# Moving the mask of a weight matrix from GpSimd to VectorE in a fused layernorm kernel

**Profiler page.** How to read it: one execution, slowest core, us unless ns; L and a number is a source line. 1 busy time by engine, 2 the same in 40 slices (tenths; PEclk the granted TensorE clock), 3 DMA queues, 4 the chain that set the end, 5 groups by cost and what they waited for, 6 DMA issues and landing times.

```text
span 1162.1 us, 14431 instructions; the slowest of 8 cores (1158.0 to 1162.1 us)
## 1 busy us (share of the span) xinstructions
PE 1123.1 (97%) x5172; PEld 566.6 (49%) x5172; DVE 761.1 (65%) x540; ACT 444.5 (38%) x378; POOL 366.7 (32%) x388
## 2 busy tenths in 40 slices
PE   4779999999989999999999999999999999999998
PEld 1234444445545555555555555555555555555554
DVE  0003111118997999999998787877878787887811
ACT  0000000004435755746546362635364545445230
POOL 3101111111686823515324141414151423223131
PEclk9979999999999999999999999999999999999999
DMA  8999999999989859476485646555555647372100
GB/s 135 186 179 193 200 183 190 183 179 174 206 196 170 159 142 172 106 158 120 103 158 116 132 100 135 107 120 100 119 113 105 128 91 146 72 161 66 37 19 28
DMA packets 45574, 156.47 MB, mean 135 GB/s; under 512 B 5312, under 2 KB 5312, under 8 KB 37440
## 3 DMA queue, kind: packets, MB, share of 16 engines
q0 software_dynamic: 22176, 113.29, 56.9%
q1 hardware_dynamic: 23328, 42.26, 11.7%
HBM read 245.74 MB, written 16.78 MB: 226 GB/s over the span
## 4 chain that ended last, share of the span: by engine, by line
PE 77%; DMA 12%; POOL 4%; issue 3%; DVE 2%; ACT 1%; POOLq 0%; DVEq 0%; ACTq 0%
PE ps L252 30%; PE ps L248 30%; PE ps L308 13%; DMA w1r<-w_in 8%; DMA WmT<-W_in 4%; POOL WmT L722 2%; PE ps L236 1%; DVE S L368 1%; PE ps L331 1%; ACT w1r L540 1%; PE ps L229 1%; PE ps L293 0%; POOL yb L731 0%; POOL yb L728 0%; POOL aux L739 0%
## 5 line engine op out<-in xcount | busy, mean ns | idle before, releaser
L368 DVE TENSOR_REDUCE S<-w1r 128x128 f32<-128x4096 f32 x80 | 352.6, 4412 | 16.0 <-ACT w1r L540 15.8
L248 PE MATMUL ps<-Ab,w2T 128*128 128x512 bf16 x864 | 327.5, 379 | 0.0
L252 PE MATMUL ps<-WmT,w2T 128*128 128x512 bf16 x864 | 327.5, 379 | 0.0
L308 PE MATMUL ps<-w2T,w1r 128*128 128x512 bf16 x832 | 182.8, 382 | 5.1 <-DMA w1r<-w_in 5.0
L540 ACT ACTIVATE w1r<-xi 128x4096 f32<-128x4096 bf16 x16 | 58.0, 3622 | 309.7 <-DMA xi<-x_in 260.4
L354 DVE TENSOR_TENSOR Ab<-ps,aux 128x512 bf16<-128x512 f32 x32 | 20.1, 684 | 222.4 <-PE ps L308 217.5
L540 ACT ACTIVATE w1r<-w2T 128x4096 f32<-128x4096 bf16 x32 | 115.9, 3623 | 90.7 <-DVE S L368 90.7
L248 PE MATMUL ps<-Ab,xi 128*128 128x512 bf16 x384 | 145.5, 379 | 0.0
L252 PE MATMUL ps<-WmT,xi 128*128 128x512 bf16 x384 | 145.5, 379 | 0.0
L248 PE MATMUL ps<-Ab,w1r 128*128 128x512 bf16 x384 | 145.5, 379 | 0.0
L252 PE MATMUL ps<-WmT,w1r 128*128 128x512 bf16 x384 | 145.5, 379 | 0.0
(11 more groups left out here) (80 smaller groups left out, 1062.8 us busy)
## 6 DMA issues: line engine op xcount, KB each, us to landing
w1r<-w_in POOLq DMA_DIRECT2D x64, 512.0 KB, 22.6
w2T<-x_in POOLq DMA_DIRECT2D x32, 1024.0 KB, 10.6
w1r<-x_in POOLq DMA_DIRECT2D x16, 1024.0 KB, 10.3
aux<-xres_in SPq DMA_DIRECT2D x64, 256.0 KB, 3.8
out_t<-aux SPq DMA_DIRECT2D x64, 256.0 KB, 5.7
xi<-x_in POOLq DMA_DIRECT2D x15, 1024.0 KB, 10.5
aux<-sm_in SPq DMA_DIRECT2D x32, 256.0 KB, 15.7
w2T<-w_in POOLq DMA_DIRECT2D x8, 512.0 KB, 32.6
```

Of the source, the lines that this page charges most:

```text
L248: m = t.matmul(unit_bank(y_unit(i))[:, :], xc(i, c), Ab32[:, c, :], start=(c == 0), stop=(c == SC - 1))
L252: m = t.matmul(unit_bank(f_unit(i))[:, :], xc(i, c), WmT32[:, c, :], start=(c == 0), stop=(c == SC - 1))
L308: i = t.matmul(ps[(b % 2) * 4 + j][:, :], w1s[:, n % 8, dd, j * 128:(j + 1) * 128], w2T32[:, d, :], start=(d == 0), stop=(d == SC - 1))
L368: v.tensor_reduce(dst, src.rearrange("p (h k l) -> p k h l", h=8, l=4), AX.XY, ALU.add).then_inc(read, 1)
```

**Starting point.**

| what | value |
|---|---|
| median of 3 runs | 1166.39 us |
| profiled execution, its own time | 1163.61 us |
| its span, slowest core | 1162.1 us |
| TensorE matmul busy | 1123.1 us (97%) |
| VectorE busy | 761.1 us (65%) |
| ScalarE busy | 444.5 us (38%) |
| GpSimd busy | 366.7 us (32%) |
| HBM read and written | 245.74 MB and 16.78 MB |

**Task.**

```python
# x (2, 4096, 4096); w1, w2, W, mask, sparse_mask (4096, 4096)
xn   = layernorm(x)                                       # over the last axis, no affine
attn = einsum('ds,td->st', w1, w2) * sparse_mask
y    = gelu(einsum('bds,st->bdt', xn, attn) + b2)         # exact gelu
f    = einsum('bsh,oh->bso', xn, W * mask)
out  = x + y + f
```

**Change tried.** GpSimd's 32 multiplications of `WmT` (512 columns each, mask in bf16) become 8 multiplications of 2048 columns on VectorE, which read the mask as bytes. The byte mask is loaded by SyncE's queue, without a cast, into six slots. GpSimd issues all eight loads of W without waiting for masks. VectorE's order is changed around the masks: the sum of x now comes ahead of the sum of squares in the first eight tiles. The sparse mask is loaded as 16 pairs of chunks in three slots in place of 32 single chunks in six, and w_mask counts 8 steps in place of 32.

```diff
@@ tensor_program
-                t.wait_ge(w_mask, c + 1)
+                t.wait_ge(w_mask, c // 4 + 1)
@@ vector_program
-                v.wait_ge(sm_ld[k % 6], 16 * (k // 6 + 1))
+                v.wait_ge(sm_ld[k // 2 % 3], 16 * (k // 6 + 1))
...
+            def mask(q):
+
+                v.wait_ge(W_ld[q], 16)
+                v.wait_ge(fm_ld[q % 6], 16 * (q // 6 + 1))
+                w = WmT[:, q * 2048:(q + 1) * 2048]
+                v.tensor_tensor(w, w, fms[:, q % 6 * 2048:(q % 6 + 1) * 2048],
+                                ALU.mult).then_inc(w_mask, 1)
...
-            x_sums(0)
-            squares_sum(0)
-            for j in range(1, 4):
-                statistics(j)
+            for j in range(4):
+                x_sums(j)
+                squares_sum(j)
+            mask(0)
             group_first(0)
-            statistics(4)
-            statistics(5)
+            mask(1)
+            x_sums(4)
+            mask(2)
+            squares_sum(4)
+            mask(3)
+            x_sums(5)
+            mask(4)
+            squares_sum(5)
+            mask(5)
             group_moments(0)
             group_scales(0)
-            statistics(6)
-            statistics(7)
+            x_sums(6)
+            mask(6)
+            squares_sum(6)
+            mask(7)
+            x_sums(7)
+            squares_sum(7)
             group_first(1)
@@ gpsimd_program
             def w_load(q):
-                if q < 3:
-                    g_.wait_ge(a_ev, 32)
-                else:
-                    g_.wait_ge(w_mask, 4 * (q - 2))
-                g_.dma_start(out=fms[:, (q % 3) * 2048:(q % 3 + 1) * 2048],
-                             in_=fm_in[q, :, :]
-                             ).then_inc(fm_ld[q % 3], 16)
                 g_.dma_start(out=WmT[:, q * 2048:(q + 1) * 2048],
-                             in_=W_in[q, :, :]
-                             ).then_inc(W_ld[q % 3], 16)
-
-            def mask(q):
-                g_.wait_ge(W_ld[q % 3], 16 * (q // 3 + 1))
-                g_.wait_ge(fm_ld[q % 3], 16 * (q // 3 + 1))
-                for k in range(4):
-                    w = WmT32[:, 4 * q + k, :]
-                    at = (q % 3) * 2048 + k * 512
-                    g_.tensor_tensor(w, w, fms[:, at:at + 512], ALU.mult).then_inc(w_mask, 1)
+                             in_=W_in[q, :, :]).then_inc(W_ld[q], 16)
...
             w_load(0)
             w_load(1)
+            x_load(6)
             w_load(2)
-            for q in range(NQ):
-                mask(q)
-                if q + 3 < NQ:
-                    w_load(q + 3)
-                if q == 0:
-                    x_load(6)
-                elif q == 2:
-                    x_load(7)
+            w_load(3)
+            x_load(7)
+            for q in range(4, NQ):
+                w_load(q)
@@ sync_program
-            def mask_load(k):
-                if k >= 6:
-                    sy.wait_ge(a_ev, k - 5)
-                sy.dma_start(out=auxs(k), in_=sm_in[k * 128:(k + 1) * 128, :]
-                             ).then_inc(sm_ld[k % 6], 16)
+            def mask_load(h):
+
+                if h >= 3:
+                    sy.wait_ge(a_ev, 2 * h - 4)
+                at = h % 3 * 2 * TS
+                sy.dma_start(out=aux[:, at:at + 2 * TS], in_=sm_in[h, :, :]
+                             ).then_inc(sm_ld[h % 3], 16)
+
+            def w_mask_load(q):
+                if q >= 6:
+                    sy.wait_ge(w_mask, q - 5)
+                sy.dma_start(out=fms[:, q % 6 * 2048:(q % 6 + 1) * 2048],
+                             in_=fm_in[q, :, :]).then_inc(fm_ld[q % 6], 16)
...
+            sy.wait_ge(x_ld[4], 16)
+            sy.wait_ge(a_ev, 32)
+            for q in range(NQ):
+                w_mask_load(q)
-            for i in range(6):
+            for i in (2, 3, 4, 5, 0, 1):
                 residual_load(i)
```

More of the change, by code:

```diff
@@ L38, in build_program @@
     b2_in = nc.dram_tensor("b2_in", [128, TS], F32, kind="ExternalInput").ap()
-    sm_in = nc.dram_tensor("sm_in", [D, TS], F32, kind="ExternalInput").ap()
+    sm_in = nc.dram_tensor("sm_in", [SC // 2, 128, 2 * TS], F32, kind="ExternalInput").ap()
     W_in = nc.dram_tensor("W_in", [NQ, 128, 2048], F32, kind="ExternalInput").ap()
@@ L87, in build_program @@
         w1_ld = [sem(f"w1_ld{i}") for i in range(8)]
-        sm_ld = [sem(f"sm_ld{i}") for i in range(6)]
+        sm_ld = [sem(f"sm_ld{i}") for i in range(3)]
         x_half = sem("x_half")
         x_ld = [sem(f"x_ld{i}") for i in range(XS)]
-        W_ld = [sem(f"W_ld{i}") for i in range(3)]
-        fm_ld = [sem(f"fm_ld{i}") for i in range(3)]
+        W_ld = [sem(f"W_ld{i}") for i in range(NQ)]
+        fm_ld = [sem(f"fm_ld{i}") for i in range(6)]
         xr_ld = [sem(f"xr_ld{i}") for i in range(6)]
@@ L137, in build_program @@
         w1s = w1r.ap().rearrange("p (s d c) -> p s d c", s=8, c=512)
-        fms = aux.ap().bitcast(BF16)
+        fms = aux.ap().bitcast(U8)
         xsq = w1r.ap()[:, 8192:16384].bitcast(F32)
@@ L801, in sync_program @@
         def sync_program(sy):
-            def mask_load(k):
-                if k >= 6:
-                    sy.wait_ge(a_ev, k - 5)
-                sy.dma_start(out=auxs(k), in_=sm_in[k * 128:(k + 1) * 128, :]
-                             ).then_inc(sm_ld[k % 6], 16)
+            def mask_load(h):
[9 more added lines that the diff above has]
+                             in_=fm_in[q, :, :]).then_inc(fm_ld[q % 6], 16)
             def residual_load(i):
                 if i < 6:
-                    sy.wait_ge(w_mask, (28, 28, 32, 32, 24, 24)[i])
+                    sy.wait_ge(w_mask, (7, 8, 3, 4, 5, 6)[i])
                 else:
@@ L825, in sync_program @@
             sy.wait_ge(w1_used, 6)
-            for k in range(SC):
-                mask_load(k)
+            for h in range(SC // 2):
+                mask_load(h)
             sy.wait_ge(x_ld[2], 16)
@@ L885 @@
             "b2_in": np.ascontiguousarray(np.broadcast_to(b2[cs:cs + TS], (128, TS))),
-            "sm_in": np.ascontiguousarray(sm[:, cs:cs + TS]),
+            "sm_in": np.ascontiguousarray(sm[:, cs:cs + TS].reshape(
+                SC // 2, 2, 128, TS).transpose(0, 2, 1, 3)).reshape(SC // 2, 128, 2 * TS),
             "W_in": chunked(Wf[cs:cs + TS, :]),
```

**After the run.** Change in run time: +0.65%.

The changed kernel takes 1173.49 us (median) against 1166.39 us: a ratio of 1.0065 with an interval of 1.0049 to 1.0081, so it is a little slower, by some 7.6 us. These are medians of five executions each. The profiled execution took 1172.6 us, and the cores' spans went from 1158.0–1162.1 us to 1168.4–1171.0 us.

A forecast was written before the change was run, and what follows sets the result against it. TensorE, busy 97% of the span, was taken as the bound, so only its waits count; masks every 6.6 us against 5.2 us move the f products' end from 352.5 to 359 us, about 6 us more: 1172 us, range 1164 to 1180.

The forecast's parts named there:

- Some 6 us more: Whole kernel: VectorE falls behind in the masking stage and TensorE, full to the end, gives nothing back; about 6 us more.
- masks follow each other every 6.6 us: VectorE's masking stage: with 4.4 us sums between masks, one mask comes every 6.6 us, against TensorE's 5.2 us for a block.
- A mask, estimated at 2.2 us: VectorE: a mask over 2048 columns takes 2.2 us, since a 4096-column sum takes 4.41 us; about 18 us for eight.
- the 3.82 us wait for a square: VectorE's first eight sums: the new order gives back this 3.82 us wait, so they end near 303 us, not 306.87.
- The wait for a load of W: Before the last 46 matmuls, begun at 340.69 us: freeing W's loads from the masks removes this wait; no separate size given.
- by the same amount: VectorE after the f products of the first six tiles: as late as those products, about 6 us, with nothing giving it back.
- Pairs of the sparse mask and the removal of the cast: Waits for w1: paired sparse masks and less cast traffic may return a microsecond or two.
- Short pauses of TensorE: TensorE's clock: short pauses may cost some clock; no size given.
- The strongest way to another outcome: VectorE takes the byte mask in 1.1 us, blocks come as fast as TensorE takes them; about 1163 us, no separate chance.

**Why the prediction was right, and which step was incomplete.**

- **The cause.** The change puts eight multiplications of 2.2 us on VectorE, 17.6 us in all, into the stage in which TensorE takes the f products of the first six tiles block by block behind the masks, and ahead of the operations with which VectorE then empties the PSUM banks of these products (the evacuations). VectorE has no room there, and TensorE, which is full from there to the end, cannot make the delay good. With half of each mask left out the kernel took 1166.33 us, with each mask multiplied twice 1190.63 us, on a chip where the kernel before took 1170.32 us (ratios 0.9965 and 1.0175); the unaltered change has 1.0065. VectorE's way from the last products of attn to the evacuations was 97.0 us before and 106.1 us after (medians of the cores); with half of the masks it was 96.5 us, with all of them and W loaded early about 104.5 us, with twice as many 121.75 us: 8.0 us for half of the masks, 17.3 us for as much again as all of them. From the evacuations to the end it was 800 to 802 us in all of these kernels, so every microsecond arrives at the end.

- **The size and the path were right.** Some 6 us more, 1172 us, were forecast, and 1173.49 us were measured. The forecast let masks follow each other every 6.6 us where TensorE needs 5.2 us for a block, so that the f products of the first six tiles would end at 359 us in place of 352.5. The traces bear this out. A mask, estimated at 2.2 us from half of a 4.41 us sum, cost 2.2 us from start to start; TensorE waited 9.6 us for masks in place of 3.4; the 3.82 us wait for a square went. The core read after the change ended its attn stage 2.1 us later than the core read before. With that taken off, the seventh mask ended at 347.4 us (forecast 347), the eighth at 353.9 us (354), and what follows the f products began 6.9 us later than before. (The forecast calls four chunks a quarter-block; they are a whole block of 2048 columns.)

- **What was luck.** Two terms that the forecast does not name nearly cancel on the way to these masks. The wait for a load of W, which the change was to remove, came back as 1.48 us of VectorE's time ahead of the fifth mask. A small cast that had been drawn out to 1.78 us while GpSimd multiplied took 0.18 us. So the second mask ended 1.1 us earlier than forecast, and the sixth, at 338.6 us, where the forecast's step of 6.6 us puts it (338.4).

- **The incomplete step: one limit where there are two.** The forecast let the loss arise in TensorE's waits for masks, and let VectorE fall behind "by the same amount". By its own mask times VectorE's last sum of the stage begins at 358.3 us, 8.9 us later than before and not 6; measured, it was 8.8 us later (360.36 us, less the 2.1). So there is a second limit: TensorE's next f product needs a bank that VectorE has emptied. In the changed kernel the two meet. The timeline after, all engines:

```profile
361.52 1.14 POOL L721 DMA_DIRECT2D xi<-x_in  x2 [89.29 <-PE ps L331]
...
369.62 1.28 POOL L734 TENSOR_TENSOR yb<-yb,tb 128x512 f32<-128x512 f32 x1 [0.20 <-POOL yb L731]
369.86 1.10 DVE L420 TENSOR_TENSOR R<-Rr,R 128x32 bf16<-128x32 f32 x1
...
370.64 1.02 PE L273 MATMUL ps<-csW,ones 128*128 128x512 f32 x2
...
370.87 2.71 DVE L469 SCALAR_TENSOR_TENSOR aux<-ps,stt,aux 128x512 f32<-128x512 f32 x4
...
371.76 1.46 PE L236 MATMUL ps<-WmT,w2T 128*128 128x512 bf16 x6
```

  TensorE (L273) is done at 371.66 us and goes on with the next f product (L236) at 371.76 us. VectorE's last small operation (L420) takes 1.10 us in place of 0.19 and ends with GpSimd's addition (L734), which stands in GpSimd's order behind the loads (L721) that waited for these f products to end. With the last four small operations at 1.12 us, as where no addition runs beside them, the evacuations would have begun 2.07 us earlier. So in this kernel the masks' pace sets the end, as forecast, and VectorE's total lies some 2 us behind it. But the pace is not what can be won back. With the masks moved early TensorE waited for none of them and began what follows the f products at 348.9 us in place of 361.9, and the kernel still took 1172.29 us, on a chip where the kernel before took 1164.12 to 1170.30 us: TensorE waited 7.85 us for a free bank instead. Of VectorE's 104.5 us to the evacuations in that run, 2.1 us are a longer wait for a root that the new order itself brought. Halving or doubling the masks moves both limits together and does not tell them apart.

- **VectorE's balance.** The two timelines of VectorE, up to the evacuations, balance so (core 5 before, core 3 after): 17.6 us of masks, 3.8 us less for the square, 1.5 us of waiting for W behind the x tiles, and 6.3 us less for two small operations that had been drawn out while GpSimd multiplied (the cast, and a product of four columns of 4.86 us, now 0.16 us). 17.6 - 3.8 + 1.5 - 6.3 = 9.0 us; measured 106.0 - 97.3 = 8.7 us. The forecast names neither of the last two terms. The rows before, all engines of the core:

```profile
309.54 1.78 DVE L406 CAST R<-R 128x32 bf16<-128x32 f32 x1
...
331.67 4.86 DVE L445 TENSOR_TENSOR stt<-stt 128x4 f32<-128x4 f32 x1
332.02 4.49 POOL L722 TENSOR_TENSOR WmT<-WmT,aux 128x512 bf16<-128x512 bf16 x4
```

  The page the Trainium skill calls SBUF — State Buffer, section Who interferes with whom, says that VectorE and GpSimd share a pair of ports which one of them holds for a whole instruction. The trace agrees in that the product was released at 336.53 us, when GpSimd's multiplications that began at 332.02 us ended (336.51 us); it was held through all four of them, and not one.

- **What did not come.** Pairs of the sparse mask and the removal of the cast were to return a microsecond or two of the waits for w1. The attn stage's last products start at a median of 262.6 us before and 262.8 us after: nothing came back. Short pauses of TensorE were to cost some clock perhaps; after its longest wait for a mask the granted clock was 0.56 from 349.73 to 353.60 us, but before the change it was 0.55 from 340.69 to 344.50 us (both mostly the lower level, 1.2 GHz), so this cost nothing more. The strongest way to another outcome, a byte mask at twice the rate, did not occur either: it takes 2.29 us; with a bf16 mask 1.22 us were measured.

- **What stays open.** A run with the masks back on GpSimd brought VectorE to its evacuations after 96.5 to 99.1 us, as before the change, but there a load of W kept GpSimd waiting for 7.2 us and the time was 1172.06 us or more; why that block took so long to land was not tried. Whether bf16 masks on VectorE would win was not settled: in the run that had them, VectorE waited 14.29 us for ScalarE, which waited for an x tile that landed late in that run; with byte masks and the same order of these loads ScalarE had not waited for it. And no run took VectorE's total away and left the masks' pace, so what the pace costs alone is known only from the 2 us above.

**What to carry to other kernels.**

When work moves to another engine, count all that this engine must do up to the next operation that someone waits for (here the emptying of PSUM banks), and not only how fast the moved pieces come. Moving the pieces forward within the same engine's order only shifted here where the matrix engine waits; leaving half of them out took the loss away. And look in the trace for small operations that take many times their usual duration: they show what a neighbouring engine costs, and what its going away gives back.

**What the runs showed of the hardware.**

- A VectorE product of 2048 columns takes 2.29 us when bf16 meets a byte mask and 1.22 us when both are bf16, so keeping the mask small in memory gave up the faster rate here.
- GpSimd can hold a small VectorE operation for longer than one of its instructions: a subtraction of 32 columns, 0.19 us elsewhere, lasted 9.11 us, from 305.68 to 314.79 us, through two GpSimd multiplications (306.04 to 310.14 and 310.66 to 314.74 us) and the 0.5 us between them. Sums of 4.41 us ran beside GpSimd's multiplications at an unchanged 4.40 us.
